# Routing of the last four chunks moved later, page tables in five pieces, scatter slots on another grid

### What does this kernel compute?

```python
x = x + cross_attention(layernorm(x), ctx)
xf = layernorm(x).reshape(4096, 256)
shared = silu(xf @ sh_gate_w) * (xf @ sh_up_w) @ sh_down_w       # hidden width 512
scores = sigmoid(xf @ router_w.T); sb = scores + e_bias          # 64 experts in 8 groups
grp = top_k(sb by group, 2).sum; keep the 4 best groups, then top_k(8) of their experts
w = scores[chosen] / sum(scores[chosen])
routed = for every token, the sum over its 8 experts of w * expert(x)   # hidden width 128
x = x + shared + routed
```

### What was edited?

`LATE` delays everything of chunk r from its turn on: chunk 4 by 4 steps, 5 by 8, 6 by 11, 7 by 14. So chunk 4 turns at step 28, chunks 5, 6 and 7 at 36, 43 and 50 (before: 24, 28, 32, 36), and the last weights come at step 59 (before: 45). Roots and norms stay. The tables come in steps 60 to 64: a start, three rows, and the end. SENT has 14 tiles before step 34 (before: 15), and the rest every 1.75 steps up to step 63 (before: every 2 up to 66). TensorE's turn waits for the ranks read before it, and its ranks for the turns that are really due.

```diff
@@ -425,13 +425,25 @@
         S_STEP = TILES + 2
         X_BANK, R_BANK = 0, 1
         R_ROOT, R_NORM, R_TURN, R_LOGITS, R_GROUPS, R_ORDER, R_CHOOSE, R_RANK, R_SLOTS, R_WEIGHTS = 6, 7, 8, 9, 10, 11, 12, 13, 14, 17
-        SENT = [i for i in range(R_SLOTS + 1, S_STEP) if i % QT != 2]
-        SENT += [S_STEP + 2 * n for n in range(TILES - len(SENT))]
-        STEPS = range(-2, SENT[-1] + 1)
+        LATE = (0, 0, 0, 0, 4, 8, 11, 14)
+        SENT = [i for i in range(R_SLOTS + 1, 22) if i % 4 != 2] + [i for i in range(22, S_STEP) if i % 3]
+        SENT += [S_STEP + 7 * n // 4 for n in range(TILES - len(SENT))]
+        STEPS = range(-2, S_STEP + CHUNKS * SG)
+
+        def step_of(r, offset):
+
+            return offset + r * QT + (LATE[r] if offset >= R_TURN else 0)
 
         def chunk_at(i, offset):
 
-            return (i - offset) // QT if (i - offset) % QT == 0 and 0 <= (i - offset) // QT < CHUNKS else None
+            for r in range(CHUNKS):
+                if step_of(r, offset) == i:
+                    return r
+            return None
+
+        def chunks_by(i, offset):
+
+            return sum(step_of(r, offset) <= i for r in range(CHUNKS))
 
         def shared_at(i):
 
@@ -1197,6 +1209,7 @@
 
                 pe.wait_ge(r_xn_ok, r + 1)
                 wait_from_one(pe, r_sc_ok, r)
+                wait_from_one(pe, r_read_ok, chunks_by(step_of(r, R_TURN), R_RANK))
                 wait_from_one(pe, r_xnT_ok, r * KD + half)
                 for q in range(QT):
                     ins = turn(psum[:, R_BANK, q * P:(q + 1) * P], r_xn[:, r * QT + q, half * P:(half + 1) * P], s_ident[:, :])
@@ -1214,7 +1227,7 @@
             def r_ranks(r):
 
                 pe.wait_ge(r_rt_ok, r + 1)
-                pe.wait_ge(r_xnT_ok, min(r + 2, CHUNKS) * KD)
+                pe.wait_ge(r_xnT_ok, chunks_by(step_of(r, R_RANK) - 1, R_TURN) * KD)
                 pe.wait_ge(r_sc_ok, r + 1)
                 half = r % 2
                 mm(psum[:, R_BANK, QT * EXPERTS:(QT + 1) * EXPERTS], s_ones[:, :], r_acc[:, (1 - half) * QT, :],
@@ -1729,23 +1742,28 @@
                 tt(r_w[:, r * QT:(r + 1) * QT, :], r_mw, r_sum.rearrange("p (q o) -> p q o", o=1).to_broadcast([P, QT, EXPERTS]),
                    ALU.mult).then_inc(r_w_ok, 1)
 
-            def r_tables():
-
-                total = r_had[:, CHUNKS, :]
+            total = r_had[:, CHUNKS, :]
+            low, high, moved, held = r_had[:, 0:CHUNKS, :], r_new, r_first, flat(r_sc[:, :, :, :])
+
+            def r_table_start():
+
                 v.link(nc.vector.tensor_tensor_scan(r_end, s_ones[:, 0:EXPERTS], total, 0.0, ALU.mult, ALU.add))
                 nc.vector.tensor_copy(r_endi, r_end)
                 v.link(tt(r_junk, r_end, total, ALU.subtract))
-                low, high, moved, held = r_had[:, 0:CHUNKS, :], r_new, r_first, flat(r_sc[:, :, :, :])
                 v.link(tt(low, low, r_junk.rearrange("p (o e) -> p o e", o=1).to_broadcast([P, CHUNKS, EXPERTS]), ALU.add))
                 tt(high, high, low, ALU.add)
                 v.link(tt(moved, moved, low, ALU.subtract))
-                low, high, moved = (view.rearrange("p c e -> p (c e)") for view in (low, high, moved))
-                for i in range(3):
+
+            def r_table_part(i):
+
+                low, high, moved = (view.rearrange("p c e -> p (c e)") for view in (r_had[:, 0:CHUNKS, :], r_new, r_first))
+                if i < 3:
                     v.link(ts(held, low, r_tno[:, i:i + 1], None, ALU.is_le))
                     v.link(stt(held, high, r_tno[:, i:i + 1], held, ALU.is_gt, ALU.mult))
                     v.link(tt(held, held, moved, ALU.mult))
                     v.link(nc.vector.tensor_reduce(r_page[:, i:i + 1], held, AX_X, ALU.add))
                     v.link(ts(r_junk, r_end, r_tno[:, i:i + 1], None, ALU.is_le, ALU.add, accum_out=r_eidf[:, i:i + 1]))
+                    return
                 v.link(tt(r_page, r_page, r_tno, ALU.add))
                 ts(r_rowi, r_page, float(P), float(SLOTS - P), ALU.mult, ALU.min)
                 ts(r_eidi, r_eidf, float(EXPERTS - 1), None, ALU.min).then_inc(r_eid_ok, 1)
@@ -1778,8 +1796,11 @@
                                      (r_norm, R_NORM), (r_order, R_ORDER), (r_choose, R_CHOOSE), (r_weights, R_WEIGHTS)):
                     if chunk_at(i, offset) is not None:
                         part(chunk_at(i, offset))
-                        if part == r_weights and chunk_at(i, offset) == CHUNKS - 1:
-                            r_tables()
+                k = i - step_of(CHUNKS - 1, R_WEIGHTS) - 1
+                if k == 0:
+                    r_table_start()
+                elif in_range(k - 1, 4):
+                    r_table_part(k - 1)
                 if i == SENT[0]:
                     d_places(0)
                 if sent_at(i) is not None and sent_at(i) + 1 < TILES:
```

### What did one profiled run look like?

The page is one execution under the profiler, slowest core; times in us unless marked ns, Lnnn a source line. Parts: engine busy times, 40 slices in busy tenths (PEclk is TensorE's granted clock), DMA queues, the critical chain, the costliest instruction groups (busy, mean ns, idle before and its releaser), DMA issues.

```text
span 2257.5 us, 40979 instructions
## 1 busy us (share of the span) xinstructions
PE 1901.4 (84%) x9016; PEld 1275.8 (57%) x9017; DVE 1695.3 (75%) x3756; ACT 1185.1 (52%) x2140; POOL 1225.2 (54%) x905
## 2 busy tenths in 40 slices
PE   6994789898898989897998887998999989999600
PEld 2331446565555656566877754656777767777500
DVE  5796999998998999985699986114666655665488
ACT  3676678786776878774668652232333323333200
POOL 0000898787877878761127776564555544555400
PEclk9996799999999999998999989998999999999855
DMA  4344312212121221328962252224666667555487
GB/s 137 122 167 192 108 57 93 99 47 97 48 97 54 90 97 47 97 62 277 340 214 99 100 177 100 80 97 150 192 212 181 188 197 224 163 149 150 166 319 276
DMA packets 167589, 324.91 MB, mean 144 GB/s; under 512 B 21666, under 2 KB 112804, under 8 KB 156452
## 3 DMA queue, kind: packets, MB, share of 16 engines
q1 hardware_dynamic: 88260, 168.14, 23.1%
q10 hardware_dynamic: 51552, 78.65, 12.0%
q0 software_dynamic: 27648, 76.58, 9.2%
HBM read 173.61 MB, written 149.69 MB: 143 GB/s over the span
## 4 chain that ended last, share of the span: by engine, by line
PE 55%; DVE 21%; issue 9%; ACT 6%; DMA 5%; POOL 2%; ACTq 1%; DVEq 1%; SPq 0%; POOLq 0%
PE psum L1306 12%; DVE arena L1487 8%; PE psum L1318 7%; PE psum L1061 5%; PE psum L1028 5%; PE psum L1244 4%; PE psum L1299 3%; DMA arena<-d_outs 3%; PE psum L969 3%; DVE arena L1504 2%; PE psum L972 2%; ACT arena L726 2%; PE psum L1077 2%; PE psum L1257 2%; ACT psum L753 2%
## 5 line engine op out<-in xcount | busy, mean ns | idle before, releaser
L1487 DVE TENSOR_TENSOR_SCAN arena<-psum,arena 128x512 f32<-128x512 f32 x512 | 622.0, 1266 | 36.4 <-ACT psum L753 29.6
L598 POOL TENSOR_TENSOR arena<-arena 128x2048 f32<-128x2048 f32 x128 | 580.3, 4534 | 0.1
L636 POOL DMA_INDIRECT d_outs<-arena x320 | 306.8, 959 | 292.2 <-DVE arena L1822 193.9
L753 ACT ACTIVATE psum<-arena,a_neg 128x512 f32 (+1 forms) x512 | 350.4, 689 | 125.9 <-DVE arena L1487 122.3
L1028 PEld LDWEIGHTS psum<-s_ident,arena 128*128 128x128 f32 x2048 | 242.8, 145 | 302.8 <-ACT arena L726 114.5
L1061 PE MATMUL psum<-arena,s_ident 128*128 128x512 f32 x768 | 405.5, 611 | 0.0
L1028 PE MATMUL psum<-s_ident,arena 128*128 128x128 f32 x2048 | 312.3, 283 | 72.2 <-ACT arena L726 54.0
L1306 PE MATMUL psum<-arena 128*128 x1280 | 337.8, 387 | 12.1 <-DMA arena<-in_experts 10.3
L629 POOL DMA_INDIRECT d_rows<-arena,s_ct x256 | 249.5, 975 | 104.2 <-issue 77.7
L726 ACT ACTIVATE arena<-psum,s_ct 128x512 f32<-128x512 f32 x384 | 259.1, 675 | 49.1 <-PE psum L1028 36.1
L1813 DVE TENSOR_TENSOR arena<-arena,psum 128x128 f32<-128x128 f32 x320 | 92.2, 288 | 204.8 <-ACT arena L902 204.0
(11 more groups left out here) (210 smaller groups left out, 2790.2 us busy)
## 6 DMA issues: line engine op xcount, KB each, us to landing
d_rows<-arena SPq DMA_DIRECT2D x40, 1056.0 KB, 12.3
arena<-d_rows ACTq DMA_DIRECT2D x320, 132.0 KB
arena<-d_bc SPq DMA_DIRECT2D x128, 256.0 KB, 3.2
arena<-d_outs ACTq DMA_DIRECT2D x32, 1024.0 KB, 7.2
arena<-in_experts SPq DMA_DIRECT2D x64, 384.0 KB
arena<-d_delta SPq DMA_DIRECT2D x9, 1024.0 KB, 4.9
arena<-d_xc SPq DMA_DIRECT2D x9, 1024.0 KB, 7.8
arena<-d_sz SPq DMA_DIRECT2D x9, 1024.0 KB, 7.0
```

The lines of the kernel that those rows point to most:

```text
L598: nc.gpsimd.tensor_tensor(c_dbx[:, n % 2, :].rearrange("p (g t) -> p g t", g=DG), c_u[:, c % 2, :].rearrange("p (g t) -> p g t", g=DG), b, ...
L636: pool.indirect_dma_start(d_outs, bass.IndirectOffsetOnAxis(ap=e_idx[b], axis=0), e_o[b], None).then_inc(e_st[b], 16)
L753: nc.scalar.activation(psum[:, DA + g % DA_BANKS, :], c_delta[:, c % 2, g * CHUNK:(g + 1) * CHUNK], ACT.Exp, scale=a_neg[:, g, n:n + 1]).t ...
L1487: nc.vector.tensor_tensor_scan(c_h[:, n % HSLOTS, g, :], psum[:, DA + g % DA_BANKS, :], c_dbx[:, n % 2, g * CHUNK:(g + 1) * CHUNK], c_carr ...
```

### How long did it take before?

| | |
|---|---|
| time, median of 3 (lowest, highest) | 2261.68 us (2260.43, 2263.52) |
| the profiled execution: time; span; granted TensorE clock | 2259.36 us; 2257.5 us; 0.932 |
| busy: TensorE, VectorE, ScalarE, GpSimd | 84%, 75%, 52%, 54% |
| attention steps with scatters, about 1168 to 1322 us | granted clock 0.93 |
| shared expert's steps | about 1322 to 1531 us |
| tables of pages, one run on VectorE | 1397.3 to 1409.8 us |
| scatters of GpSimd: first, last issue; each; idle before each | 1168.7, 1530.2 us; 0.96 us; 0.30 us mostly |
| experts | about 1541 to 2140 us |
| last stage | about 2140 to 2257 us |

### Did it help?

New time over old: 0.9956, so close to no change.

| | before | the change |
|---|---|---|
| time, median (lowest, highest), 10 runs each | 2261.5 us (2258.82, 2267.33) | 2251.59 us (2244.84, 2256.02) |
| ratio to before, 95% interval | | 0.9956 [0.9943, 0.9969] |
| the profiled execution: time; span; granted clock | 2259.36 us; 2257.5 us; 0.932 | 2250.65 us; 2248.6 us; 0.933 |

The change is faster by 9.9 us of the medians. Shares of busy time say nothing here: TensorE stays at 84%, VectorE at 75%. The stages say more. This table has marks of TensorE's timeline, in us from one mark to the next, for the two kernels and for the five of the experiments, one profiled execution each; the first score is the first score product of attention, and "down" is a shared down projection, of which there are eight.

What follows compares the result with a forecast made beforehand. VectorE was taken to pace the attention steps and TensorE the shared expert's, with scatters not binding. Attention -14, tables -11 and added shared-step work +14 gave -11 us: 2251 us, range 2241 to 2262.

Steps and rivals of the forecast that it cites:

- The tables: Shared expert's down projections: unbroken tables held TensorE 9.4 us; five pieces of about 3 us fit VectorE's idle time, minus 11 us.
- The attention stage: Attention steps: the delays push one whole chunk of VectorE routing, about 17 us, past step 33, some 14 us less time.
- Turns, logits and one ranking in the shared steps: TensorE-bound shared steps: turns and logits of chunks 5 and 6 and one ranking, with waits, add 14 us.
- The scatter stream doesn't bind: GpSimd's scatters: from first issue at 1168.7 us, about 325 us plus residual additions, to about 1506 us, where it ended at 1531.
- Experts and gather keep their length: Experts and gather: no change in length expected from the change.
- The way to slower: Shared steps: VectorE routing of chunks 5 to 7 stalls each some 10 us; 30 us against 25 saved, about 2268 us; slower 0.10.

### Why was the prediction right, and where one step of it missed?

The forecast was 2251 us with a range of 2241 to 2262 us; measured were 2251.59 us, 9.9 us below before. The main cause is the tables of pages. They were one run of 12.5 us on VectorE, ahead of the product that frees a bank for TensorE, and TensorE stood still for 9.4 us of it and then took 8.72 us for a down projection that takes 6.91 us elsewhere. With the tables in five pieces and nothing else changed, the kernel took 2250.52 us, ratio 0.9949 [0.9932, 0.9967], as fast as the whole change at 0.9956 [0.9943, 0.9969]. The delays, that is the later turns and all that follows them in the routing of the last four chunks, add nothing to it in sum.

- **The tables, forecast -11 us: right.** From the first to the eighth down projection the time fell from 169.2 to 158.0 us, 11.2 us, in the kernel with the split tables alone. Pieces of about 3 us fit whole between two products: the intervals between down projections in which they are made are 22.97 us, as without them. The 1.8 us of the slow down projection were part of it, as forecast.
- **The attention stage, forecast -14 us, since one chunk's routing on VectorE leaves it: right.** The profile of the change shows -14.2 us, those of the three other kernels with the delays -10.8 to -12.1 us. VectorE lost 19.6 us of work there (232.1 to 212.5), where the forecast put 17.
- **Turns, logits and one ranking in the shared steps, forecast +14 us: right in size, in part by luck.** Against the kernel with the tables alone, the stretch between the first and the eighth down projection grew by 14.2 us. TensorE's busy time there grew by only 9.6 us (148.94 to 158.56); the other 4.6 us are waits. But 3.4 us of the 14.2 are not the price of the routing: with the scatters from step 34 on put two steps later the stretch is 168.7 us, so it grew by 10.7 us. The forecast hit 14 with 1.8 us of stall and 1.6 us of slow matmuls in it that it had not counted. In the change the two sides of the delays cancel: alone they gave 2259.37 us, ratio 0.9989 [0.9979, 0.9998].
- **"The scatter stream doesn't bind": this step missed.** It doesn't set the end in the changed kernel, as forecast: the last scatter issue began at 1515.0 us (forecast about 1506), and TensorE was done at about 1520 us. But the copies that feed it stand in ScalarE's queue ahead of the eviction that a turn of TensorE waits for. Two copies of 1.9 us each, with 2.0 us of waiting for a free buffer, were ahead of it when TensorE waited 6.6 us, and the eight matmuls of the next shared gate took 5.75 us where they take 3.60 us. With the scatters from step 34 on put two steps later and all else as changed, the wait was 1.3 us and the kernel took 2243.26 us, ratio 0.9916 [0.9901, 0.9930]. So the sum was right while about 8 us of what the delays can give stayed behind this queue. That it is the delays that give them is an inference: the later scatters were not run without the delays, but with the tables alone the turn at that step, there chunk 7's, waits only 2.5 us. The first four shared steps should have come out shorter, since only 23.90 us of TensorE work are in them against 26.79 us with the tables alone; they stayed at 30.6 us because of it.
- **Experts and gather keep their length: right within a profile's noise.** From the first expert matmul to the end it was 716.7 us before, 718.6 us in the change, 717.7 us and 716.8 us in the kernels with the tables alone and with the later scatters.
- **The way to slower** had VectorE's routing stall each of three chunks by 10 us. With the change TensorE waited for the shared product only 3.5 us and for the chosen experts only 1.8 us in all between the down projections. VectorE, busy 86.64 of 172.20 us there, had the room. The 2268 us given for this way also don't add up: 30 us more and 25 us saved on 2261.7 us are 2267 us without the added matmuls, and about 2281 us with the 14 us that the forecast put on them.

The third part of the change, the denser scatter grid, is worth nothing that shows in the time: tables alone 0.9949, with the grid 0.9954; delays and tables 0.9949, with the grid 0.9956, all with intervals of 0.0013 to 0.0018 to each side. In the profiles it takes 1.1 us from the tail behind the eighth down projection, where without it the last scatter is what the experts wait for. Not settled is why the three profiles with delays differ from the change by 2.1 to 3.4 us in the attention stage; each is one execution.

The Trainium skill's page "Perfetto Trace Analysis", section "Optimization Strategy", holds that kernels whose most contended engine changes may gain by interleaving the regimes. The delays are such a step, from VectorE's attention stage into TensorE's shared stage. The runs agree in part: the routing takes TensorE too, and alone the step gave 0.9989, but with the tables split and the late scatters two steps later the kernel came to 0.9916, against 0.9949 with the tables split alone.

### What carries over to other kernels?

A long run of small work on a helper engine cost nothing here once each piece fitted between two of the products that the busy engine waits for; cut such a run there first, before moving whole stages about. When work is moved from a stage bound by one engine to a stage bound by another, price what it takes of the second engine, since the two sides may cancel. And a producer queue that "doesn't bind" at its end can still hold others in the middle: look at which in-order queue fills its buffers, and what stands behind that instruction.

### What did the runs show of the hardware?

- TensorE's idle stretches cost twice. After 6.6 us of waiting, eight 128x512 matmuls took 5.75 us and four 128x128 turns 1.09 us, against 3.60 and 0.63 us where the wait was 1.3 us. The granted clock was 1.00, the 2.4 GHz level, from 1314.0 to 1318.3 us, before the wait; it fell during the wait, was 0.50, the 1.2 GHz level, from 1324.8 to 1330.5 us while TensorE worked again, and was back at 1.00 from 1332.3 us on. The 9.4 us of the tables were followed by a down projection of 8.72 us instead of 6.91.
- ScalarE changed between root, silu and copies in the midst of the shared steps, and each load of a table took 1.28 us; at 1318.00 us it was followed by its function at 1319.29 us. The Trainium skill's page "ScalarE: Activation LUTs", section "What ACT_TABLE_LOAD costs", has about 1283 ns for the load and about 1380 ns more for a drain. The trace agrees on the first; of the second it shows nothing between the load and the function, nor between the copy that ended at 1317.99 us and the load.
- An indirect scatter of GpSimd took 0.96 us in the median, mostly with 0.30 us before it, alike in all seven kernels.
